# First unit's bias loads issued on two queues, three of four query spreads on GpSimd

## The chip, the core and the metric

One core of a Trainium2 chip runs the whole kernel as one program. The metric is device time in microseconds, as the median of several executions. Five engines run side by side: TensorE (PE), VectorE (DVE), ScalarE (ACT), GpSimd (POOL) and SyncE (SP), which only issues DMAs. ScalarE can issue DMAs as well; its issues appear as ACTq. The core has 16 DMA engines.

## What is computed

A transformer layer over x of shape (4, 32, 32, 192), in float32. Cut to its core:

```
t = layernorm(x)                                  # over channels
q, k, v = t @ Wq + bq, t @ Wk + bk, t @ Wv + bv   # 12 heads of 16
s = q k^T / 4 + rel_bias_h[q; row] + rel_bias_w[q; column]   # 1024 x 1024 per head
x = x + softmax(s) v @ Wp + bp
h = quantise(layernorm(x))                        # 4-bit values
x = x + ffn(h)       # 192 -> 768, gelu, clip, quantise, 768 -> 192
```

The two relative biases of a query are its products with 63 vectors, one table for rows and one for columns.

## The kernel before

The kernel runs in four phases with a barrier of all engines between them. `phase_project` makes q, k and v and writes them to DRAM (`qk_parts`, `v_rows`), with q and k as two f16 parts. `phase_rel_bias` computes, for all queries, the row and the column bias and writes them to DRAM (`bias_parts`). `phase_attention` takes 12 units, each one image with four heads. The feed-forward phase ends the kernel.

In attention a unit's bias is not added but multiplied in: `mix_q[i]` has 128 rows, of which 0 to 63 hold the query parts, and the rows from `A_AT` and `B_AT` on hold bias values, against one-hot rows in `mix_k[i]`. There are five variants of `mix_q` side by side, which share the query rows and differ in bias rows. So one matmul gives scores with bias. `load_bias(sp, u, i)` fills the bias rows of buffer i for unit u with 18 DMAs: for each of two parts, one of 16 rows to two variants (256 KB), three of 16 rows (128 KB) and five of 15 rows (120 KB). Buffers 0 to 2 rotate over the units.

Two units are special. For units 0 and 1 the queries are loaded once, into variant 0 (`load_first_q`, four DMAs), and copied by engines into the other four variants, which is called a spread; `q_spread[0]` and `q_spread[1]` count them. The first unit's data is loaded inside `phase_rel_bias`.

`phase_rel_bias` has six work items, three quads by two tables, each of four chunks. For a chunk TensorE makes 16 matmuls into one of three PSUM buffers, ScalarE copies the sums out as the high f16 part, and VectorE subtracts that and writes the low part; TensorE's chunk k waits for the low part of chunk k - 3. SyncE stores an item when it is complete. Items 3 and 4 are stored only at the start of attention. ScalarE's item 5 reuses the stage of item 2 and waits for that to be stored. GpSimd turns the queries of three quads for the column table (24 copies). VectorE spreads unit 0's queries in two pairs, after items 4 and 5. SyncE issues, in this order: loads of unit 0, stores of items 0 to 2 with the one-hot rows between them, two DMAs of zero rows, the 18 bias loads of unit 0, and the store of item 5. The order on every engine is that in which the code is written.

At the start of `phase_attention` SyncE stores items 3 and 4, loads unit 1's queries, copies the one-hot rows, and loads unit 1's keys, values and bias. TensorE waits for all of unit 0's loads and its four spreads, then makes 22 rows of scores ahead of the first unit, of which VectorE takes the row maxima. The maxima are turned by TensorE, copied by ScalarE and VectorE into `mix_q[0]` and spread by GpSimd; only then can the first scores that are exponentiated start. ScalarE makes two of the four spreads of unit 1's queries, and GpSimd the other two. ScalarE's stand ahead of its first copy of maxima.

Of the kernel before, what the change touches and what calls it, by code (L numbers as in the profile page):

```python
# [23 lines left out]
SEQ = GRID * GRID  # L24
# [3 lines left out]
QUAD = 4  # L28
# [13 lines left out]
CHUNKS = GRID // PER  # L42
# [5 lines left out]
def need(eng, sem, value):  # L48

    if not isinstance(value, int) or value > 0:  # L50
        eng.wait_ge(sem, value)
# [71 lines left out]
class Operands(Keep):  # L123
# [150 lines left out]
    def load_q(self, sp, image, i):  # L274

        for r, part in enumerate((0, 0, 1, 1)):
            src = self.q_or_k(image, i, 0, part).unsqueeze(1).to_broadcast([HD, self.VARIANTS, QUAD * SEQ])
            sp.dma_start(self.mix_q[i][r:self.A_AT:4, :, :, :].rearrange("p v j t -> p v (j t)"), src).then_inc(self.loaded[i], 16)
    def load_bias(self, sp, u, i):
        ROW, COL = 0, 1  # L280
        a_parts = ((3, COL, 0), (0, ROW, 0), (1, COL, 0), (2, ROW, BLK))
        b_parts = ((3, ROW, 0), (4, ROW, BLK // 2), (0, COL, BLK), (1, ROW, BLK), (2, COL, BLK))
        for part in range(2):
            for at, n, fill in ((self.A_AT, BLK, a_parts), (self.B_AT, BLK - 1, b_parts)):
                rows = slice(at + part, at + 2 * n, 2)
                for variant, t, first in fill:
                    src = self.bias_dram[bass.ds(u, 1), part, t, first * QUAD:(first + n) * QUAD, :]
                    src = src.rearrange("u (r j) q -> (u r) (j q)", j=QUAD)
                    if fill is a_parts and variant == 3:
                        sp.dma_start(self.mix_q[i][rows, 3:5, :, :].rearrange("p v j t -> p v (j t)"),  # L290
                                     src.unsqueeze(1).to_broadcast([n, 2, QUAD * SEQ])).then_inc(self.loaded[i], 16)
                        continue
                    sp.dma_start(self.mix_q[i][rows, variant, :, :].rearrange("p j t -> p (j t)"), src).then_inc(self.loaded[i], 16)


class FfnInputs(Keep):


    CHUNKS = ((0, P), (P, C - P))
# [447 lines left out]
def phase_rel_bias(nc, tables, bias_dram, ops, prepare):  # L747
# [4 lines left out]
    TURN_AFTER, FINISH_AFTER = (2, 4), (3, 5)  # L752
    IMAGE0 = 16 * 2
    HIGH_LEFT, LOW_LEFT = (7,), (7,)
    SPREAD_AFTER = {4: (1, 2), 5: (3, 4)}
    with Phase(nc, "rb") as ph:
        q_parts = ops.q_parts
        stage = ops.stage[::-1] + [ph.sb("stage2", [P, 2, BATCH, SEQ], F16)]
# [5 lines left out]
        prep = prepare(ph)  # L764
        block = ph.block()
        work = ops.WORK
        chunks = CHUNKS

        @block.gpsimd
        def _(pool):  # L770
            def turn_queries(quad):
                if quad >= 2:
                    pool.wait_ge(mm_done, (work.index((quad - 2, 1)) + 1) * chunks)
                q = q_parts[quad][:, :, :].rearrange("p b (R C r c) -> p b C R c r", R=2, C=2, r=BLK)
                for half in range(2):
                    for image in range(BATCH):
                        pool.tensor_copy(by_column[quad % 2][:, image, half, :, :, :], q[:, image, half, :, :, :]).then_inc(q_turned, 1)  # L777
                pool.wait_ge(q_turned, (quad + 1) * 2 * BATCH)

            ops.wait_spread(pool)  # L780
            ops.wait_stored(pool)
            turn_queries(0)
            prep.pool(pool)
            pool.wait_ge(prep.ident_made, 1)
            turn_queries(1)
            turn_queries(2)

        @block.sync
        def _(sp):
            def store(i):  # L790
                sp.wait_ge(hi_done, (i + 1) * chunks)
                sp.wait_ge(lo_done, (i + 1) * chunks)
                ops.store_bias(sp, i, stage[i % stages])

            ops.wait_stored(sp)
            ops.load_first_q(sp, 0)
            ops.load_kv(sp, 0, 0)
            store(0)
            hot = (tables.hot_a, tables.hot_b, tables.parity)
            ops.load_hot(sp, *hot, 0, 4)  # L800
            store(1)
            ops.load_hot(sp, *hot, 4, 6)
            store(2)
            ops.load_hot(sp, *hot, 6, 8)
            sp.wait_ge(prepare.quantised, 2)
            sp.wait_ge(tables.tab_lo, 2 * CHUNKS)
            ops.load_zeros(sp, tables.parity)
            for item in range(2):
                sp.wait_ge(ops.image0_stored[item], IMAGE0)
            ops.load_bias(sp, 0, 0)  # L810
            store(5)
            sp.wait_ge(ops.hot_out, 16 * ops.N_HOT)

# [21 lines left out]
        def spots(i, t, ch):  # L835

            half, first = divmod(ch * PER, BLK)
            sums = b_ps[(i * chunks + ch) % RING]
            if t == 1:
                places = []  # L840
                for part in range(2):
                    st = stage[i % stages][:, part, :, :].rearrange("p b (R C r c) -> p (b R) C r c", R=2, C=2, r=BLK)
                    places.append(st[:, :, half, :, first:first + PER])
                yield sums[:, :, :, :].rearrange("p j b (R r) -> p (b R) r j", R=2), places[0], places[1]
                return
            for other in range(2):
                places = []
                for part in range(2):
                    st = stage[i % stages][:, part, :, :].rearrange("p b (R C r c) -> p b R C r c", R=2, C=2, r=BLK)
                    places.append(st[:, :, half, other, first:first + PER, :].rearrange("p b r c -> p r b c"))  # L850
                yield sums[:, :, :, other * BLK:(other + 1) * BLK], places[0], places[1]

        @block.scalar
        def _(act):
            for c in HIGH_LEFT:
                tables.make_high(act, c)
            for i, (quad, t) in enumerate(work):
                need(act, stored[i % stages], 32 * (i // stages))
                if i == 1:
                    ops.wait_stored(act)  # L860
                    ops.wait_spread(act)
                if i >= stages and i - stages < 2:
                    act.wait_ge(ops.image0_stored[i - stages], IMAGE0)
                for ch in range(chunks):
                    k = i * chunks + ch
                    act.wait_ge(mm_done, k + 1)
                    for value, hi, lo in spots(i, t, ch):
                        last = act.activation(hi, value, ACT.Copy)
                    last.then_inc(hi_done, 1)
                if i in FINISH_AFTER:  # L870
                    prep.finish(act, FINISH_AFTER.index(i))

        @block.vector
        def _(dve):
            for c in LOW_LEFT:
                tables.make_low(dve, c)
            for i, (quad, t) in enumerate(work):
                for ch in range(chunks):
                    k = i * chunks + ch
                    dve.wait_ge(hi_done, k + 1)  # L880
                    for value, hi, lo in spots(i, t, ch):
                        last = dve.tensor_tensor(lo, value, hi, ALU.subtract)
                    last.then_inc(lo_done, 1)
                if i in SPREAD_AFTER:
                    dve.wait_ge(ops.q_in[0], 16 * 4)
                    dve.wait_ge(prep.quantised, 2)
                    dve.wait_ge(tables.tab_lo, 2 * CHUNKS)
                    for variant in SPREAD_AFTER[i]:
                        dve.tensor_copy(ops.variant_of_q(0, variant), ops.variant_of_q(0, 0)).then_inc(ops.q_spread[0], 1)


def phase_attention(nc, ops, ffn_in, wt, out_dram):
# [850 lines left out]
```

## Time and profile before

| | us |
|---|---|
| median of 3 runs | 812.62 |
| lowest, highest | 812.10, 813.85 |
| the profiled execution | 813.43 |
| its span, first to last instruction | 811.6 |
| TensorE busy in it | 735.4 |
| VectorE busy | 692.1 |
| ScalarE busy | 588.3 |
| GpSimd busy | 465.9 |

TensorE is busy for 91% of the span as an average over the phases. The bias phase ends and attention starts near 145 us, where TensorE's busy share falls low; from about 185 us to 730 us it is above 90%. A time in the trace is counted from the first instruction.

### The profile page before, as it was taken

How to read it: one execution, taken by the hardware profiler on the slowest of the kernel's cores; microseconds unless marked ns; L12 is line 12 of the kernel's file. 1: busy time of each engine (PE TensorE's matmuls, PEld its weight loads, DVE VectorE, ACT ScalarE, POOL GpSimd, SP SyncE). 2: the span in 40 equal slices, each digit the busy share in tenths (PEclk: the TensorE clock that was granted, in tenths of full speed). 3: DMA queues.
4: the chain of work that ended last, by engine and by line, in shares of the span. 5: the costliest groups of instructions: out<-in, count | busy, mean ns of one | idle time of the engine just before them, and what ended most of it. 6: DMA issues, size and time to landing. Idle time of an engine off the chain costs nothing. (4 is left out here: it accounts for less than half of the span.)

```text
span 811.6 us, 14644 instructions
## 1 busy us (share of the span) xinstructions
PE 735.4 (91%) x5480; PEld 373.5 (46%) x5480; DVE 692.1 (85%) x926; ACT 588.3 (72%) x1027; POOL 465.9 (57%) x339
## 2 busy tenths in 40 slices
PE   3999674569999999999999999999999999988995
PEld 1656563334444444444444444444444444335663
DVE  4697687788999898889999888899998888857996
ACT  2545374067888778887888788878888788878885
POOL 6879892477473846648373846648373544422441
PEclk9999897689999999999999999999999999999998
DMA  5767798999978593939678493939669030014312
GB/s 152 212 210 235 249 292 222 341 216 199 158 157 165 106 194 72 208 63 213 108 149 173 93 201 71 210 70 203 118 141 183 4 85 7 8 49 115 109 54 78
DMA packets 65450, 119.62 MB, mean 147 GB/s; under 512 B 10691, under 2 KB 46628, under 8 KB 57436
## 3 DMA queue, kind: packets, MB, share of 16 engines
q1 hardware_dynamic: 63748, 118.14, 63.0%
q8 instruction: 44, 0.72, 0.4%
q10 hardware_dynamic: 1632, 0.54, 0.3%
q14 instruction: 26, 0.21, 0.1%
HBM read 82.39 MB, written 31.46 MB: 140 GB/s over the span
## 5 line engine op out<-in xcount | busy, mean ns | idle before, releaser
L1240 DVE TENSOR_REDUCE at_neg_max<-at_r_ps 128x1 f16<-128x1024 f32 x384 | 450.5, 1217 | 53.5 <-PE at_r_ps L1088 52.8
L1189 ACT ACTIVATE at_probs<-at_s_ps 128x512 f32<-128x512 f32 x768 | 412.9, 600 | 99.9 <-PE at_s_ps L1109 98.2
L1109 PE MATMUL at_s_ps<-op_mix_q,op_mix_k 128*128 128x512 f16 x768 | 262.2, 383 | 3.8 <-POOL op_mix_q L991 2.8
L1088 PE MATMUL at_r_ps<-op_mix_k,op_mix_q 128*128 128x256 f16 (+1 forms) x1920 | 236.2, 255 | 21.2 <-DMA op_mix_q<-bias_parts 12.3
L1121 PE MATMUL at_o_ps<-at_probs,op_v_u 128*32 128x512 f32 x1536 | 204.1, 604 | 0.0
L1088 PEld LDWEIGHTS at_r_ps<-op_mix_k,op_mix_q 128*128 128x128 f16 x1920 | 155.6, 99 | 99.1 <-DVE at_neg_max L1240 21.9
L994 POOL COPY op_mix_q<-op_mix_q 2x4096 f16<-2x4096 f16 x48 | 171.6, 3601 | 1.5
L1109 PEld LDWEIGHTS at_s_ps<-op_mix_q,op_mix_k 128*128 128x128 f16 x768 | 74.7, 98 | 171.9 <-issue 88.3
L248 POOL MEMSET op_mix_q<- 2x10240 f32 x11 | 94.9, 8629 | 44.0 <-PE at_o_ps L1121 24.9
L998 POOL TENSOR_TENSOR at_o_sb<-at_o_sb,at_inv_rows 128x512 f32<-128x512 f32 x23 | 29.3, 1272 | 132.1 <-DVE at_inv_rows L1264 130.9
L991 POOL COPY op_mix_q<-op_mix_q 2x1024 f16<-2x1024 f16 x24 | 24.8, 1034 | 66.3 <-ACT op_mix_q L1196 66.3
L1121 PEld LDWEIGHTS at_o_ps<-at_probs,op_v_u 128*32 128x32 f32 x1536 | 30.4, 108 | 56.7 <-ACT at_probs L1189 53.0
L734 PE MATMUL pr_qk_ps<-op_mix_k,pr_w_qk 96*128 96x512 f32 x96 | 46.0, 632 | 2.9 <-ACT op_mix_k L677 2.9
L1615 ACT ACTIVATE ff_hid<-ff_h_ps,op_mix_q,wt_s 128x512 f32<-128x512 f32 x48 | 33.5, 781 | 9.7 <-PE ff_h_ps L1649 9.4
L1649 PE MATMUL ff_h_ps<-ff_y_t,wt_w_t 96*128 96x512 bf16 x96 | 28.2, 413 | 7.0 <-ACT ff_y_t L1607 5.0
L734 PEld LDWEIGHTS pr_qk_ps<-op_mix_k,pr_w_qk 96*128 96x128 f32 x96 | 19.1, 203 | 25.1 <-issue 22.5
L705 ACT ACTIVATE op_mix_q<-op_mix_q 128x512 f16<-128x512 f32 x24 | 14.6, 622 | 21.5 <-DVE op_mix_q L648 21.5
L486 POOL TENSOR_TENSOR op_mix_q<-rt_rel 128x128 f32<-128x128 f32 x64 | 29.6, 495 | 0.0
L1223 ACT ACTIVATE op_mix_q<-op_mix_q 64x4096 f16<-64x4096 f16 x2 | 7.1, 3608 | 29.5 <-DMA op_mix_q<-qk_parts 29.5
L777 POOL COPY op_mix_k<-op_mix_q 128x512 f16<-128x512 f16 x24 | 25.5, 1119 | 2.8 <-DMA v_rows<-pr_v_st 2.7
L1620 ACT ACTIVATE ff_hid_r<-ff_hid,ff_magic,wt_step 128x1536 f32<-128x1536 f32 x16 | 25.9, 1682 | 0.0
L648 DVE TENSOR_SCALAR op_mix_q<-pr_qk_ps,pr_b_qk,pr_s_qk 128x512 f32<-128x512 f32 x24 | 18.7, 800 | 6.9 <-PE pr_qk_ps L734 6.7
(155 smaller groups left out, 664.9 us busy)
## 6 DMA issues: line engine op xcount, KB each, us to landing
op_mix_q<-qk_parts SPq DMA_DIRECT2D x40, 640.0 KB, 10.7
op_mix_q<-bias_parts SPq DMA_DIRECT2D x120, 120.0 KB, 8.3
op_mix_q<-bias_parts SPq DMA_DIRECT2D x72, 128.0 KB, 8.1
qk_parts<-op_mix_q SPq DMA_DIRECT2D x24, 256.0 KB, 2.5
v_rows<-pr_v_st SPq DMA_DIRECT2D x8, 768.0 KB, 4.4
op_mix_k<-qk_parts SPq DMA_DIRECT2D x48, 128.0 KB, 13.3
op_v_u<-v_rows SPq DMA_DIRECT2D x12, 512.0 KB, 14.1
op_mix_q<-bias_parts SPq DMA_DIRECT2D x24, 256.0 KB, 8.0
```

Of the source, the lines that this page charges most:

```text
L248: pool.memset(rows, 0.0).then_inc(self.max_zeroed, 1)
L486: last = pool.tensor_tensor(out=self.diff[c % CHUNKS][:, n, :].rearrange("p (r h) -> p r h", h=QUAD), in0=rel[:, a:a + GRID, :], in1=rel[: ...
L734: last = pe.matmul(qk_ps[c][:, :], w_qk[:, h, c, :], x_t[g.s][:, h, :], start=(h == 0), stop=(h == 1))
L994: pool.tensor_copy(rows[:, first:last, :, :], rows[:, 0:1, :, :].to_broadcast([2, last - first, QUAD, GROUP])).then_inc(max_spread, 1)
L998: pool.tensor_tensor(out=o_sb[half][:, :], in0=o_sb[half][:, :], in1=inv_rows[:, :], op=ALU.mult).then_inc(norm_done, 1)
L1088: last = pe.matmul(r_ps[count % RRING][:, first // GROUP, first % GROUP:first % GROUP + n], mix_q[owner.buf][:, variant, j, qt * P:(qt + 1 ...
L1109: pe.matmul(s_ps[use % SRING][:, :], mix_k[unit.buf][:, j, keys], mix_q[unit.buf][:, ops.VARIANT_OF[kt], j, queries], start=True, stop=Tru ...
L1121: last = pe.matmul(o_ps[j * SLOT:(j + 1) * SLOT, :], v_u[unit.buf][:, kt, j, :], probs[n % PRING][:, j, :], start=(at == 0), stop=(at == K ...
L1189: act.activation(probs[n % PRING][:, j, :], s_ps[use % SRING][:, :], ACT.Exp).then_inc(s_taken, 1)
L1240: dve.tensor_reduce(neg_max[half][:, j // 2, t, j % 2:j % 2 + 1], r_ps[count % RRING][:, :, :].rearrange("p h t -> p (h t)"), AX_X, ALU.ma ...
L1615: act.activation(hid[:, t, :], h_ps[t % 3][:, :], ACT.Gelu, bias=b1_sb[:, t:t + 1], scale=wt.s1[:, t:t + 1]).then_inc(gelu_done, 1)
L1649: last = pe.matmul(h_ps[t % 3][:, :], wt.w1_t[:, h, t * P:(t + 1) * P], y_t[g.s][:, h, :], start=(h == 0), stop=(h == 1))
```

## The change

`load_bias` first makes the list of its 18 pieces and then issues those from `begin` to `end` on the queue that it is given. In `phase_rel_bias` SyncE issues the first 10 pieces. ScalarE issues the other 8, two ahead of each chunk of item 5, behind waits on `quantised` and on the tables, which SyncE has too. GpSimd makes the spreads to variants 1, 2 and 3 of unit 0's queries after its turns, and VectorE the one to variant 4 after item 5.

```diff
-    def load_bias(self, sp, u, i):
+    def load_bias(self, queue, u, i, begin=0, end=None):
...
+        places = []
         for part in range(2):
...
+                    dst = self.mix_q[i][rows, variant, :, :].rearrange("p j t -> p (j t)")
                     if fill is a_parts and variant == 3:
...
+                        dst = self.mix_q[i][rows, 3:5, :, :].rearrange("p v j t -> p v (j t)")
+                        src = src.unsqueeze(1).to_broadcast([n, 2, QUAD * SEQ])
+                    places.append((dst, src))
+        for dst, src in places[begin:end]:
+            queue.dma_start(dst, src).then_inc(self.loaded[i], 16)
...
-    SPREAD_AFTER = {4: (1, 2), 5: (3, 4)}
+    SPREAD_BY_POOL, SPREAD_BY_DVE = (1, 2, 3), (4,)
+    BY_SYNC, PER_CHUNK = 10, 2
...
             turn_queries(2)
+            pool.wait_ge(ops.q_in[0], 16 * 4)
+            pool.wait_ge(prep.quantised, 2)
+            pool.wait_ge(tables.tab_lo, 2 * CHUNKS)
+            for variant in SPREAD_BY_POOL:
+                pool.tensor_copy(ops.variant_of_q(0, variant), ops.variant_of_q(0, 0)).then_inc(ops.q_spread[0], 1)
...
-            ops.load_bias(sp, 0, 0)
+            ops.load_bias(sp, 0, 0, 0, BY_SYNC)
...
+                if i == len(work) - 1:
+                    act.wait_ge(prep.quantised, 2)
+                    act.wait_ge(tables.tab_lo, 2 * CHUNKS)
                 for ch in range(chunks):
                     k = i * chunks + ch
+                    if i == len(work) - 1:
+                        first = BY_SYNC + ch * PER_CHUNK
+                        ops.load_bias(act, 0, 0, first, first + PER_CHUNK)
...
-                if i in SPREAD_AFTER:
...
-                    for variant in SPREAD_AFTER[i]:
-                        dve.tensor_copy(ops.variant_of_q(0, variant), ops.variant_of_q(0, 0)).then_inc(ops.q_spread[0], 1)
+            dve.wait_ge(ops.q_in[0], 16 * 4)
+            dve.wait_ge(prep.quantised, 2)
+            dve.wait_ge(tables.tab_lo, 2 * CHUNKS)
+            for variant in SPREAD_BY_DVE:
+                dve.tensor_copy(ops.variant_of_q(0, variant), ops.variant_of_q(0, 0)).then_inc(ops.q_spread[0], 1)
```

SyncE's program from the zero rows (`rt_parity`) to the barrier, before, with the waits of each row behind it; `bias_parts` are the biases in DRAM, `rb_stage` is the stage of item 5:

```order
L239 DMA op_mix_q<-rt_parity 1x40x512 [waits rt_tab_lo,wt_quantised]
L239 DMA op_mix_q<-rt_parity 1x40x512
L290 DMA op_mix_q<-bias_parts 16x2x4096 [waits op_image0_stored1,op_image0_stored0]
L293 DMA op_mix_q<-bias_parts 16x4096 x3
L293 DMA op_mix_q<-bias_parts 15x4096 x5
L290 DMA op_mix_q<-bias_parts 16x2x4096
L293 DMA op_mix_q<-bias_parts 16x4096 x3
L293 DMA op_mix_q<-bias_parts 15x4096 x5
L183 DMA bias_parts<-rb_stage 128x4x1024 [waits rb_lo_done,rb_hi_done]
L183 DMA bias_parts<-rb_stage 128x4x1024
L86 UNCONDITIONAL_BRANCH [waits op_hot_out]
```

And now:

```order
L239 DMA op_mix_q<-rt_parity 1x40x512 [waits rt_tab_lo,wt_quantised]
L239 DMA op_mix_q<-rt_parity 1x40x512
L296 DMA op_mix_q<-bias_parts 16x2x4096 [waits op_image0_stored1,op_image0_stored0]
L296 DMA op_mix_q<-bias_parts 16x4096 x3
L296 DMA op_mix_q<-bias_parts 15x4096 x5
L296 DMA op_mix_q<-bias_parts 16x2x4096
L183 DMA bias_parts<-rb_stage 128x4x1024 [waits rb_lo_done,rb_hi_done]
L183 DMA bias_parts<-rb_stage 128x4x1024
L86 UNCONDITIONAL_BRANCH [waits op_hot_out]
```

The last eight loads of the second part are gone from it. ScalarE's program in item 5, before; `rb_b_ps` are the sums in PSUM, and the last two rows copy turned weights:

```order
L868 ACTIVATE rb_stage<-rb_b_ps 128x8x16x8 [waits rb_mm_done,op_bias_stored2]
L868 ACTIVATE rb_stage<-rb_b_ps 128x8x16x8 [waits rb_mm_done] x3
L1448 ACTIVATE wt_w_t<-rb_w_ps 128x576 [waits wt_turned]
L1448 ACTIVATE wt_w_t<-rb_w_ps 128x576
L86 UNCONDITIONAL_BRANCH
```

And now:

```order
L296 DMA op_mix_q<-bias_parts 16x4096 [waits rt_tab_lo,wt_quantised,op_bias_stored2]
L296 DMA op_mix_q<-bias_parts 16x4096
L883 ACTIVATE rb_stage<-rb_b_ps 128x8x16x8 [waits rb_mm_done]
L296 DMA op_mix_q<-bias_parts 16x4096
L296 DMA op_mix_q<-bias_parts 15x4096
L883 ACTIVATE rb_stage<-rb_b_ps 128x8x16x8 [waits rb_mm_done]
L296 DMA op_mix_q<-bias_parts 15x4096 x2
L883 ACTIVATE rb_stage<-rb_b_ps 128x8x16x8 [waits rb_mm_done]
L296 DMA op_mix_q<-bias_parts 15x4096 x2
L883 ACTIVATE rb_stage<-rb_b_ps 128x8x16x8 [waits rb_mm_done]
L1462 ACTIVATE wt_w_t<-rb_w_ps 128x576 [waits wt_turned]
L1462 ACTIVATE wt_w_t<-rb_w_ps 128x576
```

The eight loads stand in pairs ahead of the four copies, and the wait for the store of item 2 now stands on the first load.

## Rows read from the trace of the kernel before

**Rows 1.** Timeline of SyncE's queue: start us, us, what, count

```profile
125.12 5.31 SPq L239 DMA_DIRECT2D op_mix_q<-rt_parity  x2
130.53 0.65 SPq L290 DMA_DIRECT2D op_mix_q<-bias_parts  x1
131.23 6.00 SPq L293 DMA_DIRECT2D op_mix_q<-bias_parts  x8
...
137.96 5.98 SPq L293 DMA_DIRECT2D op_mix_q<-bias_parts  x8
144.04 1.03 SPq L183 DMA_DIRECT2D bias_parts<-rb_stage  x2
145.55 5.89 SPq L183 DMA_DIRECT2D bias_parts<-op_mix_q  x4
151.48 6.94 SPq L264 DMA_DIRECT2D op_mix_q<-qk_parts  x4
```

**Rows 2.** Timeline behind the barrier, in brackets idle before and releaser

```profile
146.40 1.87 PE L1088 MATMUL at_r_ps<-op_mix_k,op_mix_q 128*128 128x128 f16 x10 [12.31 <-DMA op_mix_q<-bias_parts]
...
165.74 7.12 ACT L1223 ACTIVATE op_mix_q<-op_mix_q 64x4096 f16<-64x4096 f16 x2 [29.50 <-DMA op_mix_q<-qk_parts]
165.77 7.13 POOL L1003 COPY op_mix_q<-op_mix_q 64x4096 f16<-64x4096 f16 x2 [11.59 <-DMA op_mix_q<-qk_parts]
...
166.51 0.28 PE L1099 MATMUL at_s_ps<-op_ident,at_neg_max 128*128 128x128 f16 x2
...
172.88 0.76 ACT L1196 ACTIVATE op_mix_q<-at_s_ps 2x256 f16<-2x256 f16 x2
173.70 1.04 POOL L991 COPY op_mix_q<-op_mix_q 2x1024 f16<-2x1024 f16 x1 [0.81 <-ACT op_mix_q L1196]
...
174.80 0.61 PE L1109 MATMUL at_s_ps<-op_mix_q,op_mix_k 128*128 128x512 f16 x1 [2.84 <-POOL op_mix_q L991]
```

**Rows 3.** Stretches: length, busy us of engines, PEclk, DMA share, GB/s

```profile
130.00:132.00 2.00, 0.00 (x0) 0.00 (x0) 2.00 (x2) 2.00 (x3) 0.00 (x0) 0.96 0.28 26
...
130.80:146.00 15.20, 1.89 (x16) 1.62 (x16) 7.40 (x9) 3.45 (x5) 0.45 (x1) 0.53 0.81 189
...
138.00:142.00 4.00, 0.00 (x0) 0.00 (x0) 0.67 (x1) 0.00 (x0) 0.00 (x0) 0.50 0.96 219
...
146.00:160.00 14.00, 10.53 (x60) 5.44 (x60) 12.48 (x11) 0.00 (x0) 8.18 (x1) 0.65 1.04 395
...
180.00:200.00 20.00, 19.91 (x155) 9.20 (x153) 17.54 (x17) 16.40 (x32) 17.38 (x5) 1.00 1.02 200
```

**Rows 4.** Timeline of item 5 and of the spreads

```profile
109.27 17.10 POOL L777 COPY op_mix_k<-op_mix_q 128x512 f16<-128x512 f16 x16
...
128.67 2.34 DVE L889 COPY op_mix_q<-op_mix_q 64x4096 f16<-64x4096 f16 x2
...
129.28 2.85 ACT L868 ACTIVATE rb_stage<-rb_b_ps 128x1024 f16<-128x1024 f32 x3 [1.87 <-DMA bias_parts<-rb_stage]
...
130.94 3.47 DVE L882 TENSOR_TENSOR rb_stage<-rb_b_ps,rb_stage 128x1024 f16<-128x1024 f32 x3
...
134.13 1.02 ACT L868 ACTIVATE rb_stage<-rb_b_ps 128x1024 f16<-128x1024 f32 x1 [1.99 <-PE rb_b_ps L830]
...
135.18 1.23 DVE L882 TENSOR_TENSOR rb_stage<-rb_b_ps,rb_stage 128x1024 f16<-128x1024 f32 x1 [0.77 <-ACT rb_stage L868]
136.32 2.34 DVE L889 COPY op_mix_q<-op_mix_q 64x4096 f16<-64x4096 f16 x2
```

**Rows 5.** Timeline of DMA issues on both queues at the program's start

```profile
0.72 0.46 ACTq L688 DMA_DIRECT2D pr_w_qk<-in_Wq  x1
...
5.70 0.47 ACTq L695 DMA_DIRECT2D pr_b_v<-in_bv  x1
```

**Rows 6.** The same stretch on SyncE's queue

```profile
0.73 0.99 SPq L545 DMA_DIRECT2D op_mix_k<-in_x  x2
...
12.81 0.37 SPq L545 DMA_DIRECT2D op_mix_k<-in_x  x1
```

More of the change, by code:

```diff
@@ L288, in load_bias @@
                     src = src.rearrange("u (r j) q -> (u r) (j q)", j=QUAD)
+                    dst = self.mix_q[i][rows, variant, :, :].rearrange("p j t -> p (j t)")
                     if fill is a_parts and variant == 3:
[L290 to L293, printed above, removed]
+                        dst = self.mix_q[i][rows, 3:5, :, :].rearrange("p v j t -> p v (j t)")
[3 more added lines that the diff above has]
+            queue.dma_start(dst, src).then_inc(self.loaded[i], 16)
 class FfnInputs(Keep):
@@ L883, in _ @@
                     last.then_inc(lo_done, 1)
-                if i in SPREAD_AFTER:
-                    dve.wait_ge(ops.q_in[0], 16 * 4)
-                    dve.wait_ge(prep.quantised, 2)
-                    dve.wait_ge(tables.tab_lo, 2 * CHUNKS)
-                    for variant in SPREAD_AFTER[i]:
-                        dve.tensor_copy(ops.variant_of_q(0, variant), ops.variant_of_q(0, 0)).then_inc(ops.q_spread[0], 1)
+            dve.wait_ge(ops.q_in[0], 16 * 4)
[3 more added lines that the diff above has]
+                dve.tensor_copy(ops.variant_of_q(0, variant), ops.variant_of_q(0, 0)).then_inc(ops.q_spread[0], 1)
 def phase_attention(nc, ops, ffn_in, wt, out_dram):
```

## Prediction

> **What bounds the kernel now.** The change works on one seam: the end of the bias phase and the start of attention. I read there first the queue of SyncE in the timeline, then the timeline of all engines behind the barrier, then the stretches with the share of the DMA engines.
>
> SyncE's queue [rows 1] shows the zero rows issued at 125.12 us (5.31 us), then the first unit's 18 bias loads from 130.53 to 143.94 us: two halves, each one issue of 0.65 us and eight that take 6.00 us. That is 0.74 us an issue. The last two stores of the phase follow at 144.04, the barrier is passed by 145.55, and right behind it stand four more stores of 1 MB (5.89 us) and the four loads of unit 1's queries, `load_first_q(1)`, which need 6.94 us to issue.
>
> Behind the barrier [rows 2] TensorE starts at 146.40, released by a bias load, after 12.31 us idle. It is tempting to call this the path. But follow what the first score waits for: it starts at 174.80, released by GpSimd's spread of 173.70, which followed ScalarE's copy of the maxima at 172.88. That copy stood in ScalarE's order behind two query spreads of together 7.12 us that began at 165.74, released by the landing of unit 1's queries. The transposed maxima which it copies had been there since 166.79 (TensorE's two turns from 166.51). So TensorE's own chain had 172.88 - 166.79 = 6.1 us to spare, and **the landing of unit 1's queries at 165.74 sets the time of everything later**. An earlier start of TensorE alone gives nothing; a start up to 6 us later costs nothing.
>
> What sets that landing? [rows 3]: from 146 to 160 us the DMA engines are full (share 1.04, 395 GB/s), working through six stores of 1 MB ahead of the queries. Ahead of that, in the 15.2 us from 130.8 to 146 us, the share is 0.81 at 189 GB/s: the engines wait for SyncE to issue, and 15.2 x 0.19 = 2.9 us of their time go unused. In 130 to 132 us the share is 0.28.
>
> **The change part by part.** (1) *Eight loads leave SyncE.* SyncE issues pieces 0 to 9, 0.65 + 6.00 + 0.65 = 7.3 us with the gaps 7.4, and is free at 137.9 instead of 143.94. That is 6 us off SyncE, and 8 issues on ScalarE. SyncE then waits for the high and low halves of item 5, ready at 136.4 in the trace of before [rows 4].
>
> (2) *ScalarE issues two loads ahead of each chunk of item 5.* Its first chunk started at 129.28, when the store of item 2 had landed [rows 4]; the new waits on quantising and on the tables are long met then, as SyncE passed the same ones ahead of 125.12. The cost of a DMA issue on ScalarE: at the start of the program it made ten, from 0.72 to 6.17 us, at 0.55 us each, while SyncE issued too [rows 5]. For this shape the nearest row is SyncE's 0.74, which I take; the ends are the 0.46 of its first row and 1.1, twice the mean of those ten. Eight make 5.9 us, four chunks at 1.0 us (4 x 0.95 to 1.02, the three of 129.28 and the one of 134.13) make 4.0: the last chunk ends at 129.3 + 9.9 = 139.2, against 135.15 before. Queued behind these issues on ScalarE are the chunk's evacuation, hence VectorE's low half, TensorE's chunk 3, and the copy of the turned weights; nothing else waits. VectorE's last low half (1.23 us) ends at 140.4. If ScalarE's sequencer issues while the engine works, the four chunks hide and this is 136.4 or so.
>
> (3) *The spreads.* VectorE had two pairs of 2.34 us, at 128.67 and 136.32. The first pushed its low half of chunk 0 to 130.94; without it the low half could start when chunk 0 is out, but with two issues ahead of it that is now 131.8, so its removal is worth nothing. One copy of 1.17 us stays, after 140.4, so to 141.6. GpSimd makes three, at 7.13 / 2 = 3.57 us [rows 2], from the end of its turns at 109.27 + 17.10 = 126.4 to 137.1 [rows 4]: hidden, with 4 us to the barrier. Without that cover each would cost 3.57. VectorE copies three times faster, but the place is free on GpSimd.
>
> (4) *Store and barrier.* SyncE's store(5) goes at 140.4 instead of 144.04, takes 1.03 us, and the barrier opens 0.5 us later: 142.0 instead of 145.55, **3.6 us earlier**. With the hidden chunks it is bounded by SyncE's 137.9 and VectorE's copy: about 139.5, 6 us earlier. With ScalarE's issue at 1.1 us it is 144.8, 0.7 us earlier.
>
> (5) *The DMA engines.* An earlier store helps only as far as the engines have nothing to do before it. The bytes from 130.8 to 146 us are 15.2 x 189 = 2.87 MB, of which the bias loads are 2.5 MB (two of 256 KB, six of 128, ten of 120), the rest the start of the store. With ScalarE's first load issued at 129.3, and data 1.5 us behind an issue (130.53 against the jump behind 132), both queues offer (8 issues in 9.9 us and 10 in 7.4, some 125 KB each) about 270 GB/s, over what the engines take. So they are full from 130.8. If each packet costs what it cost before, the same bytes take 15.2 x 0.81 = 12.3 us: **2.9 us gained**. The check from the other side: in 138 to 142 the rate is 219 GB/s at share 0.96, so 228 full, and 2.57 MB at that plus 0.3 MB of store at 395 are 12.0 us: 3.2 gained. The low bound is the rate of 180 to 200 us, 200 GB/s at share 1.02, with the same kind of loads queued deep: 12.9 + 0.8 = 13.6 us, 1.6 gained; with its whole 2.87 MB at 200 it is 0.8. I take 2.9, as these rows are of this very transfer.
>
> The smaller of (4) and (5) counts: 2.9 us. The queries land at 162.8, the first score starts at 171.9. TensorE's start moves to about 143, 3 us earlier, and keeps its slack. Behind it the DMA queue and the engines move together, so the loads of unit 1, wanted five steps on, keep their margin; no wait for them shows before.
>
> The Trainium skill speaks against this: "DMA: Bandwidth & Descriptors", section "Issuing engines are not separate DMA queues", says that issuing from several engines saves only the sequencer's issue time, usually small beside the transfer. The trace agrees that the engines are shared, but the share of 0.81 says that here the issue is not small; by the rule taken strictly the gain would be near zero, which is rival A.
>
> **The sum.** The profiled execution took 813.43 us, 0.81 above the median of 812.62. 813.43 - 2.9 = 810.5 for such an execution; against the median 812.62 - 2.9 = **809.7 us**.
>
> **The rivals.** *A: the transfer is hidden anyway.* The share of 0.81 could be the latency of rows that go one after the other, and two queues then lengthen each packet: the 2.87 MB need as long as before, except that they start up to 1 us earlier. Gain 0 to 1, **812.2**. For it: 180 to 200 us moves only 200 GB/s though everything is queued. Against: 228 GB/s between 138 and 142.
> *B: the stores fill in between.* Store packets run at 395 GB/s, bias rows at 228; if the engines work on one while the other waits, the barrier decides, 4 to 6 us: **807.8**. For it only that two queues now exist at once.
> *C, the slower end: issues exclude each other.* If descriptors of both queues come from one place, each of ScalarE's issues waits for one of SyncE's, 1.5 us instead of 0.74, and its first waits for the zero rows to 130.43. SyncE ends its ten after three chunks, so ScalarE's last chunk ends at 130.4 + 6 x 1.5 + 2 x 0.74 + 4.0 = 144.9, the low half at 146.1, the store's end at 147.2 against 145.07, with the DMA engines empty ahead of it: 2.1 us lost, **814.7**. It decides from the point at which an issue on ScalarE takes (144.04 - 1.2 - 4.0 - 129.3) / 8 = 1.2 us. Against it: at the start both queues issued at once, ScalarE's at 0.55, SyncE's first two at 0.50 each against 0.37 alone [rows 5, 6], a slowing of a third, not a doubling.
> The Trainium skill, "Perfetto Trace Analysis", section on the HWDGE DMA instruction, describes a descriptor generator that is locked while one issue uses it; fully exclusive issues would be rival C. The rows at the start speak against it as a doubling.
>
> **How the numbers follow.** The forecast (gain 1.8 to 3.8) has 0.60, A 0.16, B 0.14, C 0.10. The range reaches from 807.4, well into B (a gain of 5.2), to 812.3, past the low bound of (5) and over most of A; outside lie C with 0.10, the end of A with some 0.05 and the tail of B with 0.04. A measurement here can tell about 0.2%, 1.6 us. Faster by more: the forecast, B, and a little of A, 0.76; within: most of A, 0.14; slower 0.10.
>
> **What would show it.** Right: ScalarE's eight issues near 0.75 us; SyncE free near 138; barrier near 142; DMA share near 1 from 131 on; ScalarE's query spreads starting near 162.8 and the first score near 171.9, and the shift unchanged to the end. GpSimd's three copies done near 137. Wrong: issues over 1.2 us (C); a share near 1 but at under 200 GB/s (A); the first score moved by more than 4 us (B); or a new wait of TensorE at unit 1's bias loads five steps into unit 0, which would give the gain back.

## The result and the profile after

| | us | ratio to before, 95% interval |
|---|---|---|
| before, 20 runs | 813.01 | |
| changed, 20 runs | 810.88 | 0.9973 [0.9964, 0.9982] |
| changed, profiled execution | 812.12, span 810.3 | |
| changed, measured again beside others, 11 runs | 812.29, before 813.39 | 0.9986 [0.9973, 0.9999] |

The changed kernel is faster by 2.1 us in the first measurement and 1.1 us in the second. Both times lie inside the range, the second only just (812.29 against its end at 812.3). The forecast was a gain of 2.9 within a band of 1.8 to 3.8: the second measurement lies below that band.

The timeline of the changed kernel at the seam, of all three engines that work there (SyncE's queue, ScalarE and its queue, GpSimd), answers to [rows 1, 4]:

```profile
124.52 5.33 SPq L239 DMA_DIRECT2D op_mix_q<-rt_parity  x2
125.53 10.68 POOL L795 COPY op_mix_q<-op_mix_q 64x4096 f16<-64x4096 f16 x3
...
128.48 1.40 ACTq L296 DMA_DIRECT2D op_mix_q<-bias_parts  x2
129.93 1.02 ACT L883 ACTIVATE rb_stage<-rb_b_ps 128x1024 f16<-128x1024 f32 x1 [3.44 <-PE rb_b_ps L839]
129.95 3.38 ACTq L296 DMA_DIRECT2D op_mix_q<-bias_parts  x2
129.96 8.04 SPq L296 DMA_DIRECT2D op_mix_q<-bias_parts  x10
...
135.05 1.02 ACT L883 ACTIVATE rb_stage<-rb_b_ps 128x1024 f16<-128x1024 f32 x1 [0.65 <-issue]
135.07 1.61 ACTq L296 DMA_DIRECT2D op_mix_q<-bias_parts  x2
...
139.08 0.93 SPq L183 DMA_DIRECT2D bias_parts<-rb_stage  x2
140.48 9.18 SPq L183 DMA_DIRECT2D bias_parts<-op_mix_q  x4
```

ScalarE issues a pair 0.02 us after it has started a copy, so its sequencer issues while the engine works, and the chunks hide behind the issues (0.80 us each in the median). The barrier opens at 140.48 instead of 145.55. GpSimd's three copies take 10.68 us and end at 136.2, under cover. This execution was 0.6 us ahead already at the zero rows (124.52 against 125.12), ahead of anything changed, and I take that off below: what is left of the barrier's move is 4.5 us. The traced execution is also not the median one. It took 1.2 us more than the median of its kernel and has a span 1.3 us shorter than the traced one of the kernel before (810.3 against 811.6), of which 0.7 are left when the 0.6 is taken off. So the traces show where time moves, and a single one of them does not show all of the 2.1.

Behind the barrier, against [rows 2]:

```profile
145.52 1.87 PE L1102 MATMUL at_r_ps<-op_mix_k,op_mix_q 128*128 128x128 f16 x10 [12.18 <-DMA op_mix_q<-bias_parts]
...
163.36 7.12 ACT L1237 ACTIVATE op_mix_q<-op_mix_q 64x4096 f16<-64x4096 f16 x2 [24.52 <-DMA op_mix_q<-qk_parts]
...
172.42 0.61 PE L1123 MATMUL at_s_ps<-op_mix_q,op_mix_k 128*128 128x512 f16 x1 [0.84 <-POOL op_mix_q L1005]
...
188.30 0.38 PE L1123 MATMUL at_s_ps<-op_mix_q,op_mix_k 128*128 128x512 f16 x1 [0.80 <-issue]
...
190.11 0.27 PE L1113 MATMUL at_s_ps<-op_ident,at_neg_max 128*128 128x128 f16 x2
```

The queries land 1.8 us sooner (2.4 less the 0.6). TensorE's start moves by only 0.3. And at 188.30, the first score of step 5 of unit 0, which in the program stands behind the wait for unit 1's loads, there is a new idle of 0.80 us. The trace calls it "issue". What identifies it is the landing of the last of unit 1's bias loads: that load was issued at 176.9 and took 11.3 us, so it landed at 188.2. The two other traces with this wait agree, experiment 4 (landed 187.0, score at 187.08) and experiment 12 (190.7 and 190.82). The row to hold against the last one of these is, in the kernel before,

```profile
191.41 0.27 PE L1099 MATMUL at_s_ps<-op_ident,at_neg_max 128*128 128x128 f16 x2
```

These are the turned maxima at the end of step 5. They come 1.3 us sooner, 0.7 when the 0.6 is taken off: of the 1.8 us most is given back between the first score and here, and 0.7 is also what is left at the end of the span. The stretches, against [rows 3]:

```profile
130.80:146.00 15.20, 1.55 (x20) 1.34 (x21) 6.33 (x7) 4.31 (x6) 10.93 (x3) 0.60 0.99 219
142.00:145.40 3.40, 0.00 (x0) 0.00 (x0) 0.00 (x0) 0.00 (x0) 3.40 (x1) 0.50 0.97 264
132.00:142.00 10.00, 1.07 (x16) 0.90 (x16) 5.31 (x7) 4.16 (x5) 5.73 (x3) 0.59 1.01 203
146.00:160.00 14.00, 12.02 (x61) 5.94 (x60) 13.36 (x12) 0.00 (x0) 3.11 (x1) 0.50 1.06 410
```

The share rises from 0.81 to 0.99 as forecast, but the rate only from 189 to 219 GB/s. From 132 to 142 us, where almost all that moves is bias rows (the first store is issued at 139.08), it is 203 at share 1.01, where the kernel before made 204 in the same ten us at share 0.90: more busy time for the same bytes. From 142 to 145.4 us the kernel before is the one with engines unused:

```profile
142.00:145.40 3.40, 0.00 (x0) 0.00 (x0) 0.00 (x0) 0.00 (x0) 0.00 (x0) 0.50 0.67 164
```

Its share is 0.67 at 164 GB/s, against 0.97 at 264 now. These 3.4 x 100 = 0.34 MB are most of the 15.2 x 30 = 0.46 MB that came in addition, which are worth 1.2 us at 395 GB/s.

### The profile page after: what moved, and what is told of

The parts are those of the page before. It is cut to its first block and busy times, and to the rows that moved or that the text cites. A ratio compares the mean times of both kernels' runs of the same rounds, so it can differ in the third digit from the quotient of the medians.

```text
span 810.3 us, 14644 instructions
## 1 busy us (share of the span) xinstructions
PE 738.7 (91%) x5480; PEld 374.3 (46%) x5480; DVE 689.0 (85%) x923; ACT 588.5 (73%) x1027; POOL 476.9 (59%) x342
## 5 line engine op out<-in xcount | busy, mean ns | idle before, releaser
L1102 PE MATMUL at_r_ps<-op_mix_k,op_mix_q 128*128 128x256 f16 (+1 forms) x1920 | 241.0, 258 | 16.7 <-DMA op_mix_q<-bias_parts 12.2
L1102 PEld LDWEIGHTS at_r_ps<-op_mix_k,op_mix_q 128*128 128x128 f16 x1920 | 157.7, 100 | 97.4 <-DVE at_neg_max L1254 19.4
L1008 POOL COPY op_mix_q<-op_mix_q 2x4096 f16<-2x4096 f16 x48 | 171.7, 3603 | 1.5
```

Of the source, the lines that this page charges most:

```text
L1008: pool.tensor_copy(rows[:, first:last, :, :], rows[:, 0:1, :, :].to_broadcast([2, last - first, QUAD, GROUP])).then_inc(max_spread, 1)
L1102: last = pe.matmul(r_ps[count % RRING][:, first // GROUP, first % GROUP:first % GROUP + n], mix_q[owner.buf][:, variant, j, qt * P:(qt + 1 ...
```

## The experiments

All kernels compute the whole result. Ratios are to the kernel before on the same chip.

**1. The split alone.** The change without the moved spreads.

```diff
-    SPREAD_BY_POOL, SPREAD_BY_DVE = (1, 2, 3), (4,)
+    SPREAD_AFTER = {4: (1, 2), 5: (3, 4)}
...
-            for variant in SPREAD_BY_POOL:
-                pool.tensor_copy(ops.variant_of_q(0, variant), ops.variant_of_q(0, 0)).then_inc(ops.q_spread[0], 1)
...
-            for variant in SPREAD_BY_DVE:
+                if i in SPREAD_AFTER:
...
+                    for variant in SPREAD_AFTER[i]:
```

> The changed kernel with the four spreads of unit 0's queries back on VectorE, in pairs after items 4 and 5 as before; only the split of the bias loads stays. Theory 1 (the DMA engines limit, and the last landing of unit 1's bias loads, at 189.5 us before and 188.3 in the changed kernel, sets the later times): VectorE's last copies end near 141.4, so the barrier comes 1.0 to 1.3 us later than the 140.5 of the changed kernel, but the DMA engines still have bias rows to move then; time as the changed kernel, 0.9973 of before within 0.1%, and TensorE still waits some 0.8 us at step 5 of unit 0. Rival (the barrier sets it): 1.0 to 1.3 us slower than the changed kernel, 0.9987.

Measured 0.9988 [0.9972, 1.0003]. The barrier was at 141.78 us, as computed, but this execution was 0.7 us later at the zero rows (125.22 against 124.52), so only 0.6 of the 1.3 us come from the spreads. The interval holds both the changed kernel's ratio and the rival's, so the time settles nothing. Its trace shows neither a later landing of the queries (38.7 us behind the zero rows, 38.8 in the changed kernel) nor the wait at step 5; it does not show where a later barrier would cost.

**2. The spreads alone.**

```diff
-            ops.load_bias(sp, 0, 0, 0, BY_SYNC)
+            ops.load_bias(sp, 0, 0)
...
-                    if i == len(work) - 1:
-                        first = BY_SYNC + ch * PER_CHUNK
-                        ops.load_bias(act, 0, 0, first, first + PER_CHUNK)
```

> The changed kernel with all 18 bias loads of unit 0 on SyncE again; only the move of three spreads to GpSimd stays. Theory 1: SyncE's issues end at 143.9 as before and everything behind them too; ratio 1.000 within 0.1%. Rival (the freed VectorE brings item 5 and the barrier forward): SyncE's store of item 5 waits only for its own loads, so this rival has to show a barrier before 145 us; it gives up to 1 us, 0.9988.

Measured 0.9999 [0.9987, 1.0011], barrier at 146.4. The spreads on GpSimd bring nothing by themselves, as priced.

**3. All eight ahead of the first chunk.**

```diff
-                    if i == len(work) - 1:
-                        first = BY_SYNC + ch * PER_CHUNK
-                        ops.load_bias(act, 0, 0, first, first + PER_CHUNK)
+                    if i == len(work) - 1 and ch == 0:
+                        ops.load_bias(act, 0, 0, BY_SYNC)
```

> The changed kernel with ScalarE's eight bias loads all issued ahead of its first chunk of item 5, not in pairs. The last low half then ends near 140.2 us and the barrier comes near 141.6, 1.1 us later than in the changed kernel, while ScalarE's loads are issued 1.5 us sooner. Theory 1 (DMA engines full from 132 us on): no change against the changed kernel, 0.9973 within 0.1%. Rival (barrier or ScalarE's evacuation sets it): 1 us slower than it, 0.9985.

Measured 0.9982 [0.9968, 0.9997]. The barrier came at 144.35, later than computed. The queries landed at 164.34, 39.5 us behind the zero rows, against 38.8 in the changed kernel with a barrier 3.5 us earlier (counted from the zero rows too). So a barrier moved by 3.5 us moves the landing by under 1; the time itself can't tell this kernel from the changed one. The trace shows more, and experiment 8 comes back to it: the store of item 5 was issued at 142.95, 18.1 us behind the zero rows, hardly sooner than in the kernel before (18.9).

**4. Unit 1's queries first.**

```diff
+            ops.load_first_q(sp, 1)
             for i in (3, 4):
                 ops.store_bias(sp, i, ops.stage[1 - i % 3])
-            ops.load_first_q(sp, 1)
```

> The changed kernel with unit 1's query loads issued ahead of the four stores of items 3 and 4 behind the barrier, instead of behind them. The bytes ahead of unit 1's bias loads stay the same. The queries should land near 153 us instead of 163.4. Theory 1 (unit 1's bias loads, needed at step 5 of unit 0, are the gate): the first score moves forward to near 169, limited by the turned maxima at 166.8, but TensorE's wait at step 5 grows from 0.8 to some 4 us, and the time stays within 0.5 us of the changed kernel, 0.997. Rival (my prediction's reading, the landing of the queries sets everything later): 3.5 us faster than the changed kernel, 0.993.

Measured 0.9973 [0.9962, 0.9985], as the changed kernel; the rival's 0.993 is excluded. Timeline of this kernel:

```profile
151.98 7.12 ACT L1237 ACTIVATE op_mix_q<-op_mix_q 64x4096 f16<-64x4096 f16 x2 [14.47 <-DMA op_mix_q<-qk_parts]
...
168.56 1.04 POOL L1005 COPY op_mix_q<-op_mix_q 2x1024 f16<-2x1024 f16 x1 [9.43 <-DVE op_mix_q L1262]
...
171.70 0.63 PE L1123 MATMUL at_s_ps<-op_mix_q,op_mix_k 128*128 128x512 f16 x1
...
187.08 0.38 PE L1123 MATMUL at_s_ps<-op_mix_q,op_mix_k 128*128 128x512 f16 x1 [1.67 <-issue]
```

This is the most telling trace. The queries landed 11 us sooner, the spread maxima were ready near 169.6, and still the first score started only at 171.70, with no idle ahead of it: TensorE was still at the last of its 22 rows. My expectation of 169 was wrong too, and for the same reason as the prediction's 6.1 us of slack (below). The wait at step 5 is 1.67 us, not the 4 that I had expected. It can't be called grown either, as the changed kernel run again has 1.68 (experiment 12). What TensorE waits for there is the landing of unit 1's loads, which stand behind the same bytes as before.

**5. Item 4 stored late (two queues).** 2 MB are moved behind unit 1's bias loads.

```diff
-            for i in (3, 4):
-                ops.store_bias(sp, i, ops.stage[1 - i % 3])
+            ops.store_bias(sp, 3, ops.stage[1])
...
             ffn_in.load_wp(sp)
+            ops.store_bias(sp, 4, ops.stage[0])
...
-            for stored in ops.bias_stored:
-                act.wait_ge(stored, 32 * 2)
+            act.wait_ge(ops.bias_stored[2], 32 * 2)
```

GpSimd's waits for the stores and its clearing for buffer 2 move behind its second spread of maxima in unit 0.

> The changed kernel with the store of item 4 (2 MB, needed only from unit 2 on) moved behind unit 1's bias loads, and GpSimd's clearing for buffer 2 moved behind its second spread of maxima, so that 2 MB less lie ahead of unit 1's queries and bias. Theory 1 (landing of unit 1's bias is the gate, through the DMA engines): both land about 5 us earlier, near 158 and 183; the wait at step 5 (0.8) is gone, the first score comes when TensorE's own 22 rows are through, 0.8 us earlier than 172.4; together 1.6 us faster than the changed kernel, 0.9955 of before. Rival 1 (landing of the queries sets everything and TensorE's chain has 6 us of slack, as predicted): up to 3.6 to 5 us faster than it, 0.992. Rival 2 (no DMA gate left): no change, 0.9973.

Measured 0.9957 [0.9944, 0.9970], the forecast of theory 1. The queries land at 158.10, the first score starts at 171.21 without idle, and step 5 has no wait; rival 1's 0.992 and, narrowly, rival 2's 0.9973 are outside. The moved clearing was not tried by itself. In the changed kernel nothing waited for it: it ended at 188.15, and GpSimd was then idle until its next spread of maxima at 191.78.

**6. The kernel before, with item 4 stored late.** The same edit as in experiment 5, made to the kernel before, so one queue.

```diff
             ffn_in.load_wp(sp)
+            ops.store_bias(sp, 4, ops.stage[0])
```

> The kernel before (one queue, VectorE's spreads) with the same late store of item 4. TensorE still starts near 146.4 us and its own rows end near 172.0, where the kernel before waited 2.8 us longer. Theory 1: 2.8 us faster than before, 0.9966, about what the change of two queues gave, so the same time can be had by taking bytes away; and the two-queue split is then worth only the 0.9 us by which TensorE starts sooner (against e5). Rival (the gain of the change came from the engines, not from the DMA queue): no change, 1.000.

Measured 0.9948 [0.9936, 0.9961]: no slower than experiment 5, and faster than the 0.9966 that I had forecast. TensorE starts at 146.20, and its first score at 171.79 has no idle ahead of it, where the kernel before had 2.84. Counted from the zero rows, the turned maxima of step 5 come 2.5 us sooner than in the kernel before; what the rest of the 4.2 us is, this trace does not assign. Once 2 MB are out of the way, the second queue is worth nothing that I can measure.

**7. No store beside the bias loads, and item 4 late.** Experiment 5 with this edit:

```diff
             ops.load_bias(sp, 0, 0, 0, BY_SYNC)
-            store(5)
+            ops.stage2 = stage[2]
...
-            ops.store_bias(sp, 3, ops.stage[1])
+            sp.wait_ge(ops.loaded[0], ops.loads_of(0, 1))
             ops.load_first_q(sp, 1)
+            ops.store_bias(sp, 3, ops.stage[1])
+            ops.store_bias(sp, 5, ops.stage2)
```

> The kernel with the late store of item 4, and in addition no store issued before unit 0's bias loads have landed: the store of item 5 goes behind the barrier, behind a wait for those loads, unit 1's queries and item 3. Theory 1 (after the bytes are gone TensorE's start sets the time, and that start was late because stores ran beside the tail of the bias loads): barrier near 139.5, TensorE starts near 143 instead of 145.5, first score near 169, unit 1's bias lands near 184, no wait at step 5; 4 us faster than the changed kernel, 0.992. Rival (the tail is not slowed by the stores): TensorE starts near 145.5, time as e5.

Measured 0.9949 [0.9936, 0.9962], not the 0.992 of theory 1. TensorE started at 145.62, not near 143. The theory that stores slow the tail of the bias loads falls: without any store beside them they land no sooner.

**8. The guard alone.** The changed kernel, with all stores behind the wait for unit 0's loads, item 5 first:

```diff
             ops.load_bias(sp, 0, 0, 0, BY_SYNC)
-            store(5)
+            ops.stage2 = stage[2]
...
+            sp.wait_ge(ops.loaded[0], ops.loads_of(0, 1))
+            ops.store_bias(sp, 5, ops.stage2)
             for i in (3, 4):
```

> The changed kernel with only the guard: no store issued before unit 0's bias loads have landed (item 5 stored first thing behind that wait), item 4 in its old place. TensorE starts near 143. Theory 1 (unit 1's bias, behind the same bytes, is the gate): no faster than the changed kernel, 0.997 to 0.998, with TensorE's wait moved to step 5, 1 to 3 us long. Rival (TensorE's start sets it): 2.5 us faster than the changed kernel, 0.994.

Measured 1.0018 [1.0004, 1.0032], outside both expectations. All that the change had gained is gone and somewhat more. The stretches of this kernel, and behind them three rows of its timeline:

```profile
132.00:142.00 10.00, 1.07 (x16) 0.90 (x16) 5.50 (x7) 4.15 (x5) 6.83 (x3) 0.57 0.99 197
142.00:145.40 3.40, 0.00 (x1) 0.03 (x2) 0.00 (x0) 0.00 (x0) 3.40 (x1) 0.50 0.53 104
```

```profile
145.40 1.86 PE L1104 MATMUL at_r_ps<-op_mix_k,op_mix_q 128*128 128x128 f16 x10 [11.88 <-DMA op_mix_q<-bias_parts]
...
166.76 7.12 ACT L1239 ACTIVATE op_mix_q<-op_mix_q 64x4096 f16<-64x4096 f16 x2 [28.91 <-DMA op_mix_q<-qk_parts]
...
175.82 0.61 PE L1125 MATMUL at_s_ps<-op_mix_q,op_mix_k 128*128 128x512 f16 x1 [4.28 <-POOL op_mix_q L1005]
```

Both queues issue their loads as in the changed kernel, and TensorE starts at the same time (145.40 against 145.52). Only the stores start later, at 145.17 instead of 139.08, and the queries land at 166.76 instead of 163.36. From 142 to 145.4 us the DMA engines are 0.53 full at 104 GB/s, while the last bias rows are still on their way; the changed kernel moves 264 GB/s there. The kernel before lies between the two, 0.67 full at 164 GB/s. **So the two queues do not bring the loads in sooner; they let the stores start sooner (by 4.4 us, counted from the zero rows), and the stores fill the tail of the loads.** My theory had put the cost at step 5; it stands at the first score, 4.28 us long. (That the tail is left to a few of the 16 engines is an inference; the share is a mean over them.)

How much the earlier store is worth depends on what it finds unused. From the start of the zero rows to the store's issue, and to the landing of the queries, one trace each:

| | store issued | queries land |
|---|---|---|
| 8, guard alone | 21.0 | 42.6 |
| 2, spreads alone (one queue) | 19.3 | 41.1 |
| before (one queue) | 18.9 | 40.6 |
| 3, all eight first | 18.1 | 39.5 |
| changed | 14.6 | 38.8 |

Down to 18.1 us the landing follows the store about one for one, and the kernels of one queue lie within 0.4 us of the line through those of two. The 3.5 us from there to the changed kernel bring only 0.6. So of the 1.8 us, 1.1 came with a store only 0.8 us earlier. It is also why this experiment is slower than the kernel before: the guard holds the stores back 2.1 us longer than the single queue did.

**9. One queue, the store between.** The kernel before, with item 5 stored between piece 9 and piece 10.

```diff
-            ops.load_bias(sp, 0, 0)
-            store(5)
+            ops.load_bias(sp, 0, 0, lambda: store(5))
...
+                    if middle and (part, fill is a_parts, variant, t) == (1, True, 0, ROW):
+                        middle()
```

> The kernel before, one queue, with the store of item 5 (2 MB) issued by SyncE between piece 9 and piece 10 of unit 0's bias loads instead of behind all 18. Theory 2 (formed after the first eight runs: two queues do not bring the bias loads in sooner, 145.5 us against 146.4; what they bring is that the stores start 5 us sooner and fill DMA time beside the tail of the bias rows): the store's 2 MB are moved by 146, so unit 1's queries land 1.5 to 2.5 us earlier than the 165.7 of before, TensorE starts up to 2 us later than 146.4 and eats most of its 2.8 us of slack; 0.5 to 2 us faster than before, 0.998. Rival (the gain of the change came from the second queue as such): the store only pushes the last eight loads back, no gain or slower, 1.000 to 1.003.

Measured 1.0019 [1.0010, 1.0028], the rival's value and not my 0.998. Timeline of this kernel:

```profile
138.55 1.07 SPq L183 DMA_DIRECT2D bias_parts<-rb_stage  x2
139.66 8.47 SPq L295 DMA_DIRECT2D op_mix_q<-bias_parts  x8
...
152.11 1.86 PE L1089 MATMUL at_r_ps<-op_mix_k,op_mix_q 128*128 128x128 f16 x10 [17.91 <-DMA op_mix_q<-bias_parts]
...
165.59 7.12 ACT L1224 ACTIVATE op_mix_q<-op_mix_q 64x4096 f16<-64x4096 f16 x2 [29.24 <-DMA op_mix_q<-qk_parts]
...
178.24 0.63 PE L1110 MATMUL at_s_ps<-op_mix_q,op_mix_k 128*128 128x512 f16 x1
```

The last eight loads, issued on the same queue behind 2 MB of stores, hold TensorE until 152.11, and its own rows now set the first score, without idle. I had expected up to 2 us of delay there; it is 5.7. I had also expected the queries 1.5 to 2.5 us sooner, and they land at 165.59, as before (165.74). So on one queue the early store brings nothing and delays the loads behind it. It pays only where the loads do not stand behind it, and that is what the second queue does. By the Trainium skill, "DMA: Bandwidth & Descriptors", section "Queues, rings and completion order", SyncE and ScalarE each have a ring of their own on each DMA engine, which takes turns between the rings. This pair of runs agrees: TensorE's start is 145.52 with the store on the other ring and 152.11 behind it in one.

**10. Two queues, item 4 late, zero rows behind SyncE's bias loads.**

```diff
-            ops.load_zeros(sp, tables.parity)
...
             ops.load_bias(sp, 0, 0, 0, BY_SYNC)
+            ops.load_zeros(sp, tables.parity)
```

> The kernel of two queues with the late store of item 4, and SyncE's two zero-row DMAs (5.3 us of its issue time for 80 KB) moved behind its ten bias loads. SyncE's bias loads then go from 124.5 us instead of 130.5, into DMA time that was 0.28 to 0.66 full from 128 to 132. Theory 2 (once item 4 is out of the way, the landing of unit 0's bias, and with it TensorE's start, is the gate): bias landed near 142.5 to 143.5, TensorE starts 2 to 3 us earlier than with the late store alone (145.9), first score near 169; 0.992 to 0.993 of before. Rival (the landing is bound by something else than the start of its issue): TensorE at 145.5 to 146, 0.9955.

Measured 0.9953 [0.9940, 0.9965], no better than experiment 5 and not the 0.992 to 0.993 of theory 2. SyncE's bias loads did start at 124.09, but the barrier opened at 145.33, since SyncE ends the phase with a wait for the one-hot and zero rows, and the zero rows were now last:

```profile
145.65 1.87 PE L1104 MATMUL at_r_ps<-op_mix_k,op_mix_q 128*128 128x128 f16 x10 [12.14 <-PEq L86]
```

TensorE is released by the barrier here, not by a bias load. So the run does not tell how early the bias itself landed, and the theory that TensorE's start could be brought to 143 stays untried.

**11. The same on one queue**, made to experiment 6.

```diff
-            ops.load_zeros(sp, tables.parity)
...
             ops.load_bias(sp, 0, 0)
+            ops.load_zeros(sp, tables.parity)
```

> The same with one queue and VectorE's spreads (the kernel before with the late store of item 4 and the zero rows behind all 18 bias loads). SyncE's bias loads go from 124.5 to 138, but its zero rows then take until 143.6 and must land before the barrier, so the barrier stays near 145 to 147 and TensorE starts at the barrier, near 146.5. Theory 2: 0.995 to 0.996, no better than the late store alone (0.9948), so here the second queue is worth 2 to 3 us against the kernel with two queues. Rival (SyncE's issue time does not matter): both alike.

Measured 0.9964 [0.9952, 0.9977], close to the forecast (0.995 to 0.996), TensorE at 147.02, also behind the barrier. The interval overlaps that of experiment 10; the 2 to 3 us between the two did not show.

**12. The changed kernel again**, with no edit.

> The changed kernel unchanged, beside the three others. Both theories: 0.9973 of before, within 0.0015; in the trace TensorE waits between 0 and 1 us at step 5 of unit 0, and the first score comes between 172 and 173.5 us.

Measured 0.9986 [0.9973, 0.9999]. In its trace the queries land 39.1 us behind the start of the zero rows (40.6 before, 38.8 in the first trace of the changed kernel), the first score comes at 173.99, a little over the bound of 173.5 but in an execution 1.3 us behind at the zero rows. And TensorE waits at step 5 again, for longer than expected:

```profile
190.82 0.38 PE L1123 MATMUL at_s_ps<-op_mix_q,op_mix_k 128*128 128x512 f16 x1 [1.68 <-issue]
```

## Why the prediction was right, and where it was not

The direction and the place were right: the gain arises in the landing of unit 1's queries, behind DMA engines that had idle time ahead of the barrier. The time fell into the range too, but the range was 4.9 us wide, and three of the steps below were off. The size was over, 2.9 against 2.1 and 1.1; the second is near the 0 to 1 of rival A. Step by step:

- **SyncE's issues:** 7.3 us forecast, 8.0 measured. SyncE was free at 138.0, as forecast (137.9).
- **ScalarE's issues:** forecast 0.74, measured 0.80 in the median; at the forecast size. I charged the four chunks in full, and named the hidden case as the other end; the other end is what happens. The barrier came at 140.5 instead of 142.0. It was not the smaller term, so this cost nothing. Rival C (issues exclude each other) is out.
- **The spreads:** worth nothing by themselves (experiment 2), hidden on GpSimd with 4 us to spare.
- **The DMA engines, the term of 2.9 us:** this was mis-sized. I took the share of 0.81 as 19% unused and let each packet cost what it had cost. The share did go to 0.99, but bias rows queued from two sides took longer each: 203 GB/s at share 1.01, just the 200 of the row for deeply queued loads that I had written down as the low end. That end gave 1.6 us; the queries landed 1.8 and 1.5 us sooner in two traces. TensorE's start, forecast at 143, was 145.5. The rule of rival A was right for the loads themselves: counted from SyncE's first bias load, TensorE started after 15.6 us instead of 15.9. What came in beside it is the mechanism of rival B, the stores that run beside the loads (experiments 8, 9), at 1 to 2 us and not the 4 to 6 of that rival.
- **"6.1 us to spare" on TensorE's chain:** wrong. I measured the slack at the turned maxima, but in TensorE's order the first score stands behind all 22 rows, which ended near 172.0. The slack was the 2.84 us of idle that [rows 2] shows in the row of the first score. Experiment 4 shows it: queries at 152, first score at 171.7. Experiment 9 shows it from the other side: TensorE starts 5.7 us later than before, which by the prediction costs nothing, the queries land as before, and the first score comes 3.4 us later. So the landing of the queries does not set "the time of everything later"; it sets it for the next 2.84 us. With a gain of 1.8 this did not bind, which was luck; 0.84 was left of it.
- **"The loads of unit 1 keep their margin":** wrong, and the prediction had named it as the way to lose the gain. That margin had been near nothing: the last of these loads was issued at about 181.4 in the kernel before and took 8.1 us, so it landed near 189.5, with step 5 starting at 189.6. In the changed kernel the last load was issued 3.9 us sooner (counted from the zero rows) but took 11.3 us, and the wait is 0.80 and, in experiment 12, 1.68 us. It differs between executions: experiments 1 and 3, with the same bytes ahead of these loads, show none.

Between first score and the end of step 5 the kernel before takes 16.6 us and the changed one 17.7, of which 0.8 is that wait. The other 0.3 us are not assigned.

The kernels with the late store of item 4 come out ahead: 0.9948 on one queue and 0.9957 on two. The interval of the first lies apart from the changed kernel's [0.9964, 0.9982]; that of the second overlaps it a little. The late store takes 2 MB from ahead of a gate instead of moving them faster. Which of these is the fastest, the intervals don't tell.

## What to carry to other kernels

Idle share of the DMA engines is not a reserve at the present cost of a packet: price it with the rate of a stretch where the same kind of transfer is queued deep. Read slack where the waiting instruction stands in its engine's order, from the idle ahead of it, and not from when its operands are ready. And where a queue of transfers ends in a gate, ask first which bytes need not stand ahead of it; moving 2 MB behind gave 4.2 us on one queue, where the second queue gave 2.1 and 1.1.

## What the hardware showed unexpectedly

ScalarE's sequencer issued DMAs while the engine was working: in the changed kernel four chunks and eight issues took from 128.48 to 137.75 us, where one after the other they would have needed 8 x 0.8 + 4 x 1.02 = 10.5 us and more with the stretched second pair (3.38 us, while the first of SyncE's issues ran too).

The granted TensorE clock came back at very different times after the same kind of idle. From 156 to 166 us, with 45 matmuls of the same kind in each, the kernel before had the full clock, of the two levels 2.4 GHz, and the changed one half of it, 1.2 GHz:

```profile
156.00:166.00 10.00, 5.39 (x45) 2.79 (x43) 10.00 (x10) 0.26 (x1) 0.23 (x1) 1.00 1.05 306
```

```profile
156.00:166.00 10.00, 8.75 (x45) 4.34 (x45) 10.00 (x10) 2.64 (x1) 2.61 (x1) 0.50 1.05 302
```

VectorE's reductions pace this stretch and are busy for all of it in both, so half the clock cost little: from TensorE's start to its first turn 20.9 us instead of 20.1. What decides when the clock returns, these runs don't show.
